# Mask matmuls of 132 columns for three of four blocks, a signed adjacency, and a ramp for ScalarE's compare, in a graph attention kernel

## The chip, the core and the metric

The kernel runs on one core of a Trainium2 chip. The metric is the device time of one execution in microseconds. A core has TensorE (matmuls, with a queue of weight loads of its own), VectorE, ScalarE and GpSimd, which run their own instruction streams and wait for each other by semaphores; SyncE issues the transfers.

## The reference, cut to what matters

A graph attention layer over 2048 nodes with 16 heads of 32 columns, then a layer norm, a product with the normalised adjacency on both sides, and a second layer norm. The change touches the attention.

```python
seq = (x @ W_seq).reshape(N, H, DH)                      # N=2048, H=16, DH=32
score1 = jnp.einsum('nhd,d->hn', seq, a1)
score2 = jnp.einsum('nhd,d->hn', seq, a2)
scores = leaky_relu(score1[:, :, None] + score2[:, None, :], 0.2)
scores = scores + (1.0 - adj)[None, :, :] * -65500.0
attn = softmax(scores, axis=-1)
hidden = jnp.einsum('hij,jhd->ihd', attn, seq).reshape(N, 512)
y = elu(hidden @ W_out + b_out)
```

## The kernel before

The exponential of a leaky ReLU of a sum a_i + b_j is one of two products of a factor of i and a factor of j, by the sign of a_i + b_j. So the kernel needs no 2048 x 2048 matrix of exponentials for a head. It needs the mask "a_i + b_j > 0 and j is a neighbour of i", one bit a place, and sums of weighted values over the mask and over the adjacency. Each head's values `vals` are 33 columns (32 and a one, for the softmax's denominator) with two weights, kind 0 and kind 1, 66 columns (`VC`) in all. fp16 is too coarse for them, so they are split in a high part (the value times 2^-7) and a low part (what is left, not scaled); `GC` = 132 columns are both. A third part of 66 columns holds kind 1, high and low, with its sign turned (`negated` for heads 1 to 15, the last step of `first_values` on GpSimd for head 0).

Masks and adjacency are bytes. The adjacency `adjT` is made once by ScalarE (`near`, L376) as fp8 of 2^-6, the byte 0x08, times the input's 0 or 1. For a head, 16 rows of 2048 mask bytes are made: ScalarE compares eleven of them (`compare`, L386: Sign into int8, so minus one, 0xFF, where the sum is positive) and VectorE five (`own_compare`, L566: the byte 0x08). `cut` (L571) takes the bitwise and with `adjT` on VectorE, for all 16. The same mask bytes are read in two types: as fp8e4 they stand for 2^-6, as fp8e5 for 2^-13, which is 2^-7 times as much. So high values with the one and low values with the other add up in the same 66 columns of PSUM.

TensorE's head (`head`, L1010 to L1053) has two passes over 16 blocks of 128 result rows (four PSUM banks, `g`, of four blocks, `i`, 128 columns apart) and 16 blocks `jb` of 128 neighbours:

- the adjacency pass, L1030: 256 matmuls of 66 columns, weights from `adjT`, values from the negated third part, into columns 33 to 98 of a block (33 to 65 the high sums of kind 1, 66 to 98 its low sums);
- the mask pass, L1045 and L1047: 512 matmuls of 66 columns, into columns 0 to 65 of a block; both matmuls of a pair load the same mask as weights.

`gate` is a one-column matmul (L990) that opens a bank or waits. The banks alternate between two halves of PSUM, the masks and values between two slots, from head to head. After the first bank of heads 1 to 12 eight matmuls of 128 columns (L912, L999) transpose a piece of another matrix for later, `S8`; head 13 has sixteen.

While TensorE works on head h, the others finish head h - 1 and prepare head h + 1. ScalarE's `late` (L392) copies the low sums of all blocks out of PSUM into `Rl`, divided by 2^7 (`VLOW`), then come eleven compares. VectorE's `finish_and_values` (L727) does, in this order: `weighted` (L675), `joined` (L700, kind 1's high sums plus `Rl`), `scaled` (L704, times a factor of i), `high` (L681, values for head h + 1), `whole` (L709, plus kind 0's sums), `rest` (L686), `inverse` (L713), `negated` (L692), `divided` (L717); then its five compares and the 16 cuts. TensorE's next mask pass waits for the semaphore `masked`, its next adjacency pass for `vals_ok` and `banks_read`. The last head is finished by groups (`last_late` L397, `last_group` L759), beside the first transposes for the output projection. Each engine runs its instructions in the order in which the code writes them.

Of the kernel before, what the change touches and what calls it, by code (L numbers as in the profile page):

```python
# [15 lines left out]
IW = CH // IPB  # L16
# [20 lines left out]
ONE8 = 8.0  # L37
ADJ1 = 2.0 ** -6
S_SCALE = 2.0 ** -5
# [17 lines left out]
def build(nc, x, x_turned, adj_turned, w_seq, a1, a2, w_out, b_out, out):  # L57
    ctx = ExitStack()
    with ctx:
# [14 lines left out]
        vals = sb("vals", [P, 2, NB, 3 * VC], fp16)  # L74
        Rl = sb("Rl", [P, NB, C], fp32)
# [21 lines left out]
        pick = sb("pick", [P, 4, P], fp16)  # L97
# [7 lines left out]
        spare = vals[:, 1, :, :].rearrange("p b c -> p (b c)")  # L105
# [20 lines left out]
        vf = vals[:, :, :, :].rearrange("p s b c -> p (s b c)")[:, 0:6 * K].bitcast(fp32)  # L126
# [10 lines left out]
        def sums(k, part):  # L137

            return psum[:, NG * k:NG * (k + 1), :].rearrange("p b (i w) -> p (b i) w", i=IPB)[:, :, part * C:(part + 1) * C]
# [46 lines left out]
        rest_ok = sem("rest_ok")  # L186
        vals_ok = sem("vals_ok")
        group_done = sem("group_done")
        low_ok = sem("low_ok")
        low_read = sem("low_read")  # L190
# [115 lines left out]
        def _(pool):  # L306
# [12 lines left out]
            def first_values(before, j0, j1):  # L319
# [3 lines left out]
                for kind in (0, 1):  # L323
# [11 lines left out]
                pool.wait_ge(built, n)  # L335
                pool.tensor_scalar(dst[:, :, GC:GC + VC].rearrange("p b (s c) -> p b s c", s=2),
                                   dst[:, :, 0:GC].rearrange("p b (s k c) -> p b s k c", s=2, k=2)[:, :, :, 1, :],
                                   -1.0, None, ALU.mult).then_inc(built, 1)

            pool.wait_ge(scal_ok, 2)  # L340
            for q in range(Q):
                j0, j1 = QCUTS[q], QCUTS[q + 1]
                pool.wait_ge(seq_ok, j1)
                pool.memset(seq[:, j0:j1, :, DH:C], 1.0).then_inc(ones_in, 1)
                pool.wait_ge(ones_in, q + 1)
                first_values(9 * q, j0, j1)
            pool.wait_ge(built, 9 * Q)
# [25 lines left out]
        def _(act):  # L373
# [10 lines left out]
            def compare(slot, t, h):  # L384

                act.activation(masks[:, slot, t, :].bitcast(i8), rows[:, 1 - slot, :], ACT.Sign,  # L386
                               bias=negb[:, t, bass.ds(h, 1)], scale=-1.0).then_inc(act_masked, 1)

            def late(k, heads):
                act.wait_ge(group_done, (heads + 1) * NG)  # L390
                act.wait_ge(low_read, heads)
                act.activation(Rl[:, :, :], sums(k, 2), ACT.Copy, scale=1.0 / VLOW).then_inc(low_ok, 1)  # L392

            def last_late(k, g):
                blocks = slice(IPB * g, IPB * (g + 1))
                act.wait_ge(group_done, H * NG + g + 1)
                act.activation(Rl[:, blocks, :], sums(k, 2)[:, blocks, :], ACT.Copy, scale=1.0 / VLOW).then_inc(low_ok, 1)  # L397
# [113 lines left out]
        def _(dve):  # L511
# [15 lines left out]
            def maximum():  # L527
# [8 lines left out]
                dve.tensor_scalar(negb[:, :, :], bcol[:, :, :], -1.0, None, ALU.mult).then_inc(prep, 1)  # L536

# [7 lines left out]
            def less_max():  # L545
# [5 lines left out]
                dve.wait_ge(prep, 1)  # L551
                dve.tensor_tensor(bcol[:, :, :], bcol[:, :, :], bm, ALU.subtract).then_inc(prep, 1)
                dve.tensor_tensor(Wt[:, :, 0, 0:H], up[:, :, :], bm, ALU.add).then_inc(prep, 1)
                dve.wait_ge(prep, 3)
# [10 lines left out]
            def own_compare(slot, t, h):  # L565
                dve.tensor_scalar(masks[:, slot, t, :], rows[:, 1 - slot, :], negb[:, t, bass.ds(h, 1)],  # L566
                                  ONE8, ALU.is_gt, ALU.mult).then_inc(dve_cmp, 1)
# [13 lines left out]
            def empties(c):  # L581

                dve.wait_ge(fill_mm, c + 1)
                dve.tensor_scalar(fill[:, c, :], pb[S_BANK + c][:, :], 0.0, ONE8, ALU.is_equal, ALU.mult)\
# [46 lines left out]
            for c in range(NG):  # L631
# [7 lines left out]
                              ALU.is_gt, ALU.mult).then_inc(prep, 1)  # L639
# [44 lines left out]
            def rest(slot, heads):  # L684
# [3 lines left out]
                                         ALU.mult, ALU.add).then_inc(rest_ok, 1)  # L688

            def negated(slot, heads):  # L690
                dve.wait_ge(rest_ok, heads)
                dve.tensor_scalar(vals[:, slot, :, GC:GC + VC].rearrange("p b (s c) -> p b s c", s=2),  # L692
                                  vals[:, slot, :, 0:GC].rearrange("p b (s k c) -> p b s k c", s=2, k=2)[:, :, :, 1, :],
                                  -1.0, None, ALU.mult).then_inc(vals_ok, 1)

            def joined(k, heads):
                dve.wait_ge(group_done, (heads + 1) * NG)
                dve.wait_ge(low_ok, heads)
                dve.wait_ge(hid_ok, heads)
                dve.tensor_tensor(Nm[:, :, :], sums(k, 1), Rl[:, :, :], ALU.add).then_inc(low_read, 1)  # L700

            def scaled(h, heads):
                dve.wait_ge(low_read, heads + 1)
                dve.tensor_tensor(Nm[:, :, :], Nm[:, :, :], up[:, :, bass.ds(h, 1)].broadcast_to((P, NB, C)),  # L704
                                  ALU.mult).then_inc(scaled_ok, 1)

            def whole(k, heads):
                dve.wait_ge(scaled_ok, heads)
                dve.tensor_tensor(Nm[:, :, :], sums(k, 0), Nm[:, :, :], ALU.add).then_inc(banks_read, 1)  # L709
# [10 lines left out]
            def values(h, slot, made):  # L720
# [4 lines left out]
                negated(slot, made)  # L725

            def finish_and_values(h, heads, slot):  # L727

                dve.wait_ge(rest_ok, heads - 1)
                weighted(h + 1)  # L730
                joined(slot, heads - 1)
                scaled(h - 1, heads - 1)
                high(slot, heads)
                whole(slot, heads - 1)
                rest(slot, heads)
                inverse(heads - 1)
                negated(slot, heads)
# [21 lines left out]
            def last_group(g, h, k):  # L759
# [3 lines left out]
                dve.wait_ge(low_ok, H + g)  # L763
                dve.wait_ge(group_done, NG + done)
                dve.tensor_tensor(Nm[:, blocks, :], sums(k, 1)[:, blocks, :], Rl[:, blocks, :], ALU.add)\
                   .then_inc(last_sums, 1)
                dve.wait_ge(last_sums, 2 * g + 1)
                dve.tensor_tensor(Nm[:, blocks, :], Nm[:, blocks, :], up[:, blocks, h:h + 1].broadcast_to((P, IPB, C)),
                                  ALU.mult).then_inc(last_sums, 1)
                dve.wait_ge(last_sums, 2 * g + 2)  # L770
                dve.tensor_tensor(Nm[:, blocks, :], sums(k, 0)[:, blocks, :], Nm[:, blocks, :], ALU.add)\
# [3 lines left out]
            scaled(H - 2, H - 1)  # L775
            whole(0, H - 1)
# [52 lines left out]
            dve.wait_ge(prep, 4)  # L829
# [50 lines left out]
        def _(pe):  # L880
# [129 lines left out]
            def head(h):  # L1010
# [9 lines left out]
                for g in range(NG):  # L1020
# [133 lines left out]
```

## Time and profile before

| | us |
|---|---|
| median of 3 runs | 803.03 (801.72 to 804.33) |
| the profiled execution | 804.7 |
| its span in the trace | 802.9 |
| TensorE busy, share of the span | 761.3, 95% |
| VectorE busy | 560.3, 70% |
| ScalarE busy | 443.8, 55% |
| GpSimd busy | 83.8, 10% |

The span is what the trace covers, from the first to the last instruction of the profiled execution. In the trace's rows PE is TensorE, PEld its weight loads, DVE VectorE, ACT ScalarE, POOL GpSimd; L1030 is line 1030 of the kernel. A duration of a matmul is its latency; many are under way at once, so what one costs is the distance from its start to the next one's.

### The profile page before, as it was taken

The page shows a single profiled execution, that of the slowest core. Times are in us where ns is not written, and L with a number is a line of the kernel's source. Part 1 is how long each engine was busy: PE and PEld are TensorE (multiplying, and loading weights), DVE is VectorE, ACT ScalarE, POOL GpSimd, SP SyncE. Part 2 cuts the span into 40 slices and gives each one's busy share as a digit, 9 for nine tenths or more (in the row PEclk, how much of TensorE's full clock was granted, in tenths as well). Part 3 has the DMA queues.
Part 4 walks back from the last instruction along what each step waited for, and adds up shares of the span by engine and source line. Part 5 has one row for each costly group of instructions (what it writes and reads, how often), then busy time and mean ns, then how long its engine had stood idle before and what let it go on. Part 6 is the DMA issues. An engine that isn't in the chain of part 4 may idle for free.

```text
span 802.9 us, 30349 instructions
## 1 busy us (share of the span) xinstructions
PE 761.3 (95%) x14102; PEld 559.4 (70%) x14102; DVE 560.3 (70%) x813; ACT 443.8 (55%) x358; POOL 83.8 (10%) x142
## 2 busy tenths in 40 slices
PE   7999539999999999999999999999989999999997
PEld 2344239999999999999999999544434444444443
DVE  3169897999999999999999982499942222153343
ACT  0676591988889988889888880255421111100000
POOL 3049410000000000000000000133300000011111
PEclk9999759999999999999999999999999999999999
DMA  7875101011111111111111001122100000011101
GB/s 289 344 312 214 54 26 57 30 56 57 42 32 43 56 57 43 44 43 44 56 56 43 17 5 69 41 65 65 42 0 1 1 0 1 1 53 39 40 32 47
DMA packets 20058, 50.57 MB, mean 63 GB/s; under 512 B 2336, under 2 KB 2336, under 8 KB 17888
## 3 DMA queue, kind: packets, MB, share of 16 engines
q1 hardware_dynamic: 19936, 48.67, 17.0%
q8 instruction: 110, 1.80, 0.9%
q14 instruction: 12, 0.10, 0.0%
HBM read 44.34 MB, written 4.33 MB: 61 GB/s over the span
## 4 chain that ended last, share of the span: by engine, by line
PE 85%; DVE 11%; issue 1%; DMA 1%; ACT 1%; SPq 0%; POOL 0%; POOLq 0%; DVEq 0%
PE pb L1095 26%; PE pb L1030 16%; PE pb L1047 16%; PE pb L1045 16%; PE pb L894 6%; PE pb L1065 2%; DVE S L562 2%; DVE seq L820 1%; DVE stats L795 1%; DVE rows L807 1%; DVE rows L791 1%; DVE rows L805 1%; DMA seq<-in_x_turned 1%; DVE adjT L592 1%; PE pb L912 1%
## 5 line engine op out<-in xcount | busy, mean ns | idle before, releaser
L386 ACT ACTIVATE big<-rows,negb 128x2048 int8<-128x2048 f32 x171 | 325.3, 1990 | 0.0
L1047 PE MATMUL pb<-vals,big 128*128 128x66 f16 x4096 | 256.4, 193 | 0.0
L1045 PE MATMUL pb<-vals,big 128*128 128x66 f16 x4096 | 256.3, 192 | 0.0
L1045 PEld LDWEIGHTS pb<-vals,big 128*128 128x128 fp8e4 x4096 | 253.8, 97 | 0.0
L1047 PEld LDWEIGHTS pb<-vals,big 128*128 128x128 fp8e5 x4096 | 253.5, 96 | 0.0
L571 DVE TENSOR_TENSOR big<-big,adjT 128x512 uint32<-128x512 uint32 x240 | 151.8, 685 | 0.8 <-ACT big L386 0.8
L1030 PE MATMUL pb<-vals,adjT 128*128 128x66 f16 x4096 | 133.9, 196 | 0.1
L1030 PEld LDWEIGHTS pb<-vals,adjT 128*128 128x128 fp8e4 x4096 | 131.9, 99 | 0.5 <-issue 0.4
L1095 PE MATMUL pb<-big,S 128*128 128x512 f16 x512 | 112.5, 383 | 2.7 <-ACT big L479 2.7
L1095 PE MATMUL pb<-big,adjT 128*128 128x512 f16 x512 | 110.7, 379 | 0.0
L566 DVE TENSOR_SCALAR big<-rows,negb 128x2048 uint8<-128x2048 f32 x85 | 109.0, 1289 | 2.0 <-DMA rows<-a_rows 2.0
L1095 PEld LDWEIGHTS pb<-big,S 128*128 128x128 fp8e4 x512 | 50.4, 99 | 64.9 <-ACT big L479 3.5
L1095 PEld LDWEIGHTS pb<-big,adjT 128*128 128x128 fp8e4 x512 | 50.1, 98 | 60.4
L500 ACT ACTIVATE rows<-pb 128x512 f32<-128x512 f32 x32 | 19.0, 596 | 105.9 <-PE pb L1095 105.9
L894 PE MATMUL pb<-rows,seq 128*128 128x512 f32 x128 | 61.8, 632 | 6.8 <-DMA rows<-in_L_gnn_W_seq 4.2
L1065 PE MATMUL pb<-big,vals 128*128 128x512 f32 x128 | 58.5, 599 | 1.8 <-ACT vals L463 1.5
L479 ACT ACTIVATE big<-rows 128x512 f16<-128x512 f32 x32 | 19.9, 622 | 72.6 <-DVE rows L815 72.6
L844 DVE TENSOR_TENSOR rows<-pb,rows 128x512 f32<-128x512 f32 x16 | 11.1, 692 | 70.2 <-PE pb L1095 66.6
L356 POOL TENSOR_SCALAR vals<-vals 128x512 f32<-128x512 f32 x16 | 11.3, 709 | 392.4 <-DMA vals<-in_x 391.6
L894 PEld LDWEIGHTS pb<-rows,seq 128*128 128x128 f32 x128 | 24.6, 202 | 36.8 <-issue 25.9
L376 ACT ACTIVATE adjT<-big 128x2048 fp8e4<-128x2048 f32 x16 | 30.6, 1916 | 26.1 <-DMA big<-in_adj_turned 26.1
L392 ACT ACTIVATE Rl<-pb 128x528 f32<-128x528 f32 x15 | 9.2, 611 | 58.7 <-PE pb L1047 58.7
(113 smaller groups left out, 563.4 us busy)
## 6 DMA issues: line engine op xcount, KB each, us to landing
big<-in_adj_turned SPq DMA_DIRECT2D x16, 1024.0 KB, 8.6
rows<-a_rows SPq DMA_DIRECT2D x64, 256.0 KB, 3.2
vals<-in_x SPq DMA_DIRECT2D x16, 256.0 KB, 2.5
out<-vals SPq DMA_DIRECT2D x16, 256.0 KB, 2.0
seq<-in_x_turned SPq DMA_DIRECT2D x3, 1024.0 KB, 12.6
rows<-in_L_gnn_W_seq SPq DMA_DIRECT2D x4, 256.0 KB, 4.4
big<-in_L_gnn_W_out SPq DMA_DIRECT2D x1, 1024.0 KB, 5.1
seq<-in_x_turned SPq DMA_DIRECT2D x2, 256.0 KB, 5.4
```

The costliest lines, as they stand in the source:

```text
L376: act.activation(adjT[:, b, :].bitcast(fp8), stage[:, b % NST, :], ACT.Copy, scale=ADJ1, accum_out=rsum[:, b:b + 1], saturate=False).then_ ...
L386: act.activation(masks[:, slot, t, :].bitcast(i8), rows[:, 1 - slot, :], ACT.Sign, bias=negb[:, t, bass.ds(h, 1)], scale=-1.0).then_inc(ac ...
L479: act.activation(dst, t3[:, n % 2, :], ACT.Copy, scale=LOW).then_inc(part_ok, 1)
L500: act.activation(t2[:, n % 2, :], pb[bank_of(n) + 1][:, :], ACT.Copy, scale=1.0 / LOW)\
L566: dve.tensor_scalar(masks[:, slot, t, :], rows[:, 1 - slot, :], negb[:, t, bass.ds(h, 1)], ONE8, ALU.is_gt, ALU.mult).then_inc(dve_cmp, 1)
L571: dve.tensor_tensor(m, m, adjT[:, t, :].bitcast(u32), ALU.bitwise_and).then_inc(masked, 1)
L894: last = pe.matmul(bank[:, :], xT[:, b, k, :], W[:, k, :], start=(k == 0), stop=(k == KB - 1))
L1030: pe.matmul(bank[:, i * IW + C:i * IW + C + VC], adjT[:, jb, ib * P:(ib + 1) * P].bitcast(fp8), vals[:, k, jb, GC:GC + VC], start=False, s ...
L1045: pe.matmul(bank[:, i * IW:i * IW + VC], mask.bitcast(fp8), vals[:, k, jb, 0:VC], start=False, stop=False, skip_group_check=True)
L1047: last = pe.matmul(bank[:, i * IW:i * IW + VC], mask.bitcast(fp8w), vals[:, k, jb, VC:GC], start=False, stop=(jb == NB - 1), skip_group_ch ...
L1065: last = pe.matmul(pb[2 + b % 2][:, :], hT[:, b % 2, k, :], WO[:, k, :], start=(k == 0), stop=(k == KB - 1))
L1095: last = pe.matmul(pb[bank_of(n) + s][:, :], left[:, jb, b * P:(b + 1) * P].bitcast(fp8), right[:, jb, s, :], start=(jb == 0), stop=(jb == ...
```

## The change

- **Wide mask matmuls.** In the first three blocks of a bank (`WIDE` = 3) one matmul of 132 columns with the mask as fp8e4 takes the place of the pair: high values into columns 0 to 65 of the block, low values into columns 66 to 131. Blocks now stand 132 columns apart (`IW` = `GC`). The fourth block keeps the pair and the old columns, since 4 x 132 columns are more than the 512 of a bank.
- **The adjacency bytes carry the sign.** `ADJ1` is -2^-6 (0x88). The bitwise and with 0x08 or 0x7F still gives 0x08, so masks stay positive. The adjacency pass reads kind 1 of the high and of the low part out of the 132 columns themselves, as two runs of 33 that stand 66 apart, and writes two such runs (two adjoining ones in the fourth block). The third part of `vals`, `negated` and the last step of `first_values` go; scale factors that hold the adjacency's unit change sign.
- **ScalarE's compare** is Relu of 2^40 (a + b) into int8, which is clipped to 127 (0x7F) or 0. Its bias is 2^40 b, made once by one more VectorE operation into `steepb`.
- **Low sums apart.** `late` copies 66 columns for each wide block, and in a second instruction 33 for each fourth block. `joined` adds kind 1's low sums, and a new step `lows` adds kind 0's after the scaling, for the wide blocks. `last_late` and `last_group` change alike.
- The small tensors that lay in `vals` now lie in one tensor `room` with it.

```diff
-ONE8 = 8.0
-ADJ1 = 2.0 ** -6
-S_SCALE = 2.0 ** -5
+MASK8 = 8.0
+ADJ8 = 136.0
+ADJ1 = -2.0 ** -6
+S_SCALE = -2.0 ** -5
+STEEP = 2.0 ** 40
...
-                act.activation(masks[:, slot, t, :].bitcast(i8), rows[:, 1 - slot, :], ACT.Sign,
-                               bias=negb[:, t, bass.ds(h, 1)], scale=-1.0).then_inc(act_masked, 1)
+                act.activation(masks[:, slot, t, :].bitcast(i8), rows[:, 1 - slot, :], ACT.Relu,
+                               bias=steepb[:, t, bass.ds(h, 1)], scale=STEEP).then_inc(act_masked, 1)
...
-                act.activation(Rl[:, :, :], sums(k, 2), ACT.Copy, scale=1.0 / VLOW).then_inc(low_ok, 1)
+                act.activation(by_bank(Rl[:, :, :])[:, :, 0:WIDE, :], wide_low(k), ACT.Copy, scale=1.0 / VLOW).then_inc(low_ok, 1)
+                act.activation(by_bank(Rl[:, :, :])[:, :, WIDE, C:VC], last_low(k), ACT.Copy, scale=1.0 / VLOW).then_inc(low_ok, 1)
...
+                dve.tensor_scalar(steepb[:, :, :], bcol[:, :, :], STEEP, None, ALU.mult).then_inc(prep, 1)
...
+            def lows(heads):
+                dve.wait_ge(scaled_ok, heads)
+                wide = by_bank(Nm[:, :, :])[:, :, 0:WIDE, :]
+                dve.tensor_tensor(wide, wide, by_bank(Rl[:, :, 0:C])[:, :, 0:WIDE, :], ALU.add).then_inc(low_read, 1)
...
+                        at = i * IW
+                        if i < WIDE:
+                            into = bank[:, at:at + GC].rearrange("p (s c) -> p s c", s=2)[:, :, C:VC]
+                        else:
+                            into = bank[:, at + C:at + C + VC].rearrange("p (s c) -> p s c", s=2)
                         for jb in range(NB):
-                            pe.matmul(bank[:, i * IW + C:i * IW + C + VC],
-                                      adjT[:, jb, ib * P:(ib + 1) * P].bitcast(fp8),
-                                      vals[:, k, jb, GC:GC + VC], start=False, stop=False, skip_group_check=True)
+                            pe.matmul(into, adjT[:, jb, ib * P:(ib + 1) * P].bitcast(fp8),
+                                      vals[:, k, jb, 0:GC].rearrange("p (s c) -> p s c", s=2)[:, :, C:VC],
+                                      start=False, stop=False, skip_group_check=True)
...
-                            pe.matmul(bank[:, i * IW:i * IW + VC], mask.bitcast(fp8), vals[:, k, jb, 0:VC],
-                                      start=False, stop=False, skip_group_check=True)
-                            last = pe.matmul(bank[:, i * IW:i * IW + VC], mask.bitcast(fp8w), vals[:, k, jb, VC:GC],
-                                             start=False, stop=(jb == NB - 1), skip_group_check=True)
+                            if i < WIDE:
+                                last = pe.matmul(bank[:, i * IW:i * IW + GC], mask.bitcast(fp8), vals[:, k, jb, 0:GC],
+                                                 start=False, stop=(jb == NB - 1), skip_group_check=True)
+                            else:
+                                pe.matmul(bank[:, i * IW:i * IW + VC], mask.bitcast(fp8), vals[:, k, jb, 0:VC],
+                                          start=False, stop=False, skip_group_check=True)
+                                last = pe.matmul(bank[:, i * IW:i * IW + VC], mask.bitcast(fp8w), vals[:, k, jb, VC:GC],
+                                                 start=False, stop=(jb == NB - 1), skip_group_check=True)
```

VectorE's instructions where the sums of one head are finished and the values of the next are made, before the change:

```order
53 L675 TENSOR_TENSOR Wt<-seq,vv 128x1056
54 L700 TENSOR_TENSOR Nm<-pb,Rl 128x528
55 L704 TENSOR_TENSOR Nm<-Nm,up 128x528
56 L681 TENSOR_SCALAR vals<-Wt 128x16x66
57 L709 TENSOR_TENSOR Nm<-pb,Nm 128x528
58 L686 SCALAR_TENSOR_TENSOR vals<-vals,Wt 128x16x66
59 L713 RECIPROCAL recip<-Nm 128x16
60 L692 TENSOR_SCALAR vals<-vals 128x16x66
61 L717 TENSOR_TENSOR seq<-Nm,recip 128x16x32
```

and after it, where `room` stands for the values:

```order
53 L687 TENSOR_TENSOR Wt<-seq,vv 128x1056
54 L705 TENSOR_TENSOR Nm<-pb,Rl 128x528
55 L693 TENSOR_SCALAR room<-Wt 128x16x66
56 L709 TENSOR_TENSOR Nm<-Nm,up 128x528
57 L698 SCALAR_TENSOR_TENSOR room<-room,Wt 128x16x66
58 L715 TENSOR_TENSOR Nm<-Nm,Rl 128x4x99
59 L719 TENSOR_TENSOR Nm<-pb,Nm 128x528
60 L723 RECIPROCAL recip<-Nm 128x16
61 L727 TENSOR_TENSOR seq<-Nm,recip 128x16x32
```

The high and the remaining values each moved ahead by one step, an addition of 4 x 99 elements came in, the negation went, and the last four steps now stand without another between them.

TensorE's instructions at the start of a bank in the mask pass, after the change; before it the rows were pairs of L1045 and L1047 of 128x66 all through:

```order
98 L1069 MATMUL pb<-room,big 128x66
99 L1003 MATMUL pb<-adjT 128x1
100 L1064 MATMUL pb<-room,big 128x132 x48
101 L1067 MATMUL pb<-room,big 128x66
102 L1069 MATMUL pb<-room,big 128x66
```

48 wide matmuls stand where 96 short ones stood, and 16 pairs follow.

## Rows read from the trace of the kernel before

**Rows 1.** Page, busy time in us (share of the span) xinstructions.

```profile
PE 761.3 (95%) x14102; PEld 559.4 (70%) x14102; DVE 560.3 (70%) x813; ACT 443.8 (55%) x358; POOL 83.8 (10%) x142
```

**Rows 2.** Page, the chain of work that ended last, shares of the span by line.

```profile
PE pb L1095 26%; PE pb L1030 16%; PE pb L1047 16%; PE pb L1045 16%; PE pb L894 6%; PE pb L1065 2%; DVE S L562 2%; DVE seq L820 1%; DVE stats L795 1%; DVE rows L807 1%; DVE rows L791 1%; DVE rows L805 1%; DMA seq<-in_x_turned 1%; DVE adjT L592 1%; PE pb L912 1%
```

**Rows 3.** Windows of heads 2, 13 and 14: us, busy of each engine, granted clock, DMA.

```profile
164.87:189.17 24.30, 24.30 (x787) 24.30 (x784) 22.89 (x32) 21.43 (x12) 0.00 (x0) 1.00 0.15 48
432.77:457.77 25.00, 25.00 (x799) 25.00 (x796) 24.08 (x34) 21.43 (x12) 0.00 (x0) 1.00 0.13 41
457.77:481.63 23.86, 23.86 (x779) 23.86 (x776) 20.61 (x29) 21.43 (x12) 0.00 (x0) 1.00 0.02 5
```

**Rows 4.** Chain in order of time, head 14: start us, us, what.

```profile
457.77 2.01 PE pb L1030 x64
...
465.84 0.05 PE pb L1045
```

**Rows 5.** TensorE timeline in head 3: start us, us, engine, line, operation.

```profile
201.05 0.38 PE L912 MATMUL pb<-ident,S 128*128 128x128 fp8e4 x4
201.27 0.39 PE L999 MATMUL pb<-ident,S 128*128 128x128 fp8e4 x4
201.49 0.19 PE L1045 MATMUL pb<-vals,big 128*128 128x66 f16 x1
```

**Rows 6.** VectorE timeline, first adjacency product: start us, us [idle before].

```profile
624.57 0.69 DVE L844 TENSOR_TENSOR rows<-pb,rows 128x512 f32<-128x512 f32 x1 [4.91 <-PE pb L1095]
...
631.47 0.69 DVE L844 TENSOR_TENSOR rows<-pb,rows 128x512 f32<-128x512 f32 x1 [4.91 <-PE pb L1095]
```

**Rows 7.** TensorE timeline near the start.

```profile
29.46 3.64 PE L935 MATMUL pb<-seq,vals 128*32 128x512 f32 x32
...
39.00 1.88 PE L894 MATMUL pb<-rows,seq 128*128 128x512 f32 x4
```

**Rows 8.** Lines by form: xcount | busy us, mean ns | idle before.

```profile
L1045 PEld LDWEIGHTS pb<-vals,big 128*128 128x128 fp8e4 x4096 | 253.8, 97 | 0.0
...
L397 ACT ACTIVATE Rl<-pb 128x132 f32<-128x132 f32 x4 | 1.1, 281 | 22.6 <-PE pb L1047 22.6
```

**Rows 9.** VectorE timeline, finishing head 3 and after.

```profile
214.23 0.71 DVE L700 TENSOR_TENSOR Nm<-pb,Rl 128x528 f32<-128x528 f32 x1 [1.32 <-PE pb L1047]
214.97 0.71 DVE L704 TENSOR_TENSOR Nm<-Nm,up 128x528 f32<-128x528 f32 x1
215.60 0.70 DVE L681 TENSOR_SCALAR vals<-Wt 128x1056 f16<-128x1056 f32 x1
...
218.00 0.25 DVE L713 RECIPROCAL recip<-Nm 128x16 f32<-128x16 f32 x1
218.17 0.41 DVE L692 TENSOR_SCALAR vals<-vals 128x1056 f16<-128x1056 f16 x1
218.50 0.68 DVE L717 TENSOR_TENSOR seq<-Nm,recip 128x512 f32<-128x512 f32 x1
219.09 1.28 DVE L566 TENSOR_SCALAR big<-rows,negb 128x2048 uint8<-128x2048 f32 x1
...
235.90 1.25 DVE L675 TENSOR_TENSOR Wt<-seq,vv 128x1056 f32<-128x1056 f32 x1
238.62 0.71 DVE L700 TENSOR_TENSOR Nm<-pb,Rl 128x528 f32<-128x528 f32 x1 [1.46 <-PE pb L1047]
```

**Rows 10.** ScalarE timeline of the same stretch.

```profile
213.53 0.61 ACT L392 ACTIVATE Rl<-pb 128x528 f32<-128x528 f32 x1 [2.81 <-PE pb L1047]
214.04 20.93 ACT L386 ACTIVATE big<-rows,negb 128x2048 int8<-128x2048 f32 x11
```

**Rows 11.** ScalarE timeline, end of the heads.

```profile
506.11 0.87 ACT L463 ACTIVATE vals<-pb 128x384 f32<-128x384 f32 x2
512.28 0.45 ACT L463 ACTIVATE vals<-pb 128x128 f32<-128x128 f32 x2 [5.30 <-PE pb L1060]
```

**Rows 12.** VectorE timeline near the start.

```profile
39.20 0.28 DVE L541 TENSOR_REDUCE top<-pb 16x1 f32<-16x128 f32 x1 [0.25 <-PE pb L949]
```

More of the change, by code:

```diff
@@ L15 @@
 GC = 2 * VC
-IW = CH // IPB
+IW = GC
+WIDE = IPB - 1
 NACT = 11
@@ L73, in build @@
         rows = sb("rows", [P, 2, N], fp32)
-        vals = sb("vals", [P, 2, NB, 3 * VC], fp16)
-        Rl = sb("Rl", [P, NB, C], fp32)
+        room = sb("room", [P, 6336], fp16)
+        Rl = sb("Rl", [P, NB, VC], fp32)
         Nm = sb("Nm", [P, NB, C], fp32)
@@ L103, in build @@
         stage = big[:, 0:32 * K].bitcast(fp32).rearrange("p (s n) -> p s n", s=NST)
-        spare = vals[:, 1, :, :].rearrange("p b c -> p (b c)")
+        VN = NB * GC
+        vals = room[:, 0:2 * VN].rearrange("p (s b c) -> p s b c", s=2, b=NB)
+        spare = room[:, VN:]
+        pick = room[:, 4608:5120].rearrange("p (c n) -> p c n", c=4)
+        steepb = room[:, 5120:5632].bitcast(fp32).rearrange("p (b h) -> p b h", b=NB)
         fill = spare[:, 0:N // 2].bitcast(u8).rearrange("p (c n) -> p c n", c=NG)
@@ L125, in build @@
         t3 = rf[:, 3072:4096].rearrange("p (s n) -> p s n", s=2)
-        vf = vals[:, :, :, :].rearrange("p s b c -> p (s b c)")[:, 0:6 * K].bitcast(fp32)
+        vf = room[:, 0:6 * K].bitcast(fp32)
         hT = vf[:, 0:1024].rearrange("p (s k n) -> p s k n", s=2, k=KB)
@@ L724, in values @@
                 rest(slot, made)
-                negated(slot, made)
             def finish_and_values(h, heads, slot):
-                dve.wait_ge(rest_ok, heads - 1)
+                dve.wait_ge(vals_ok, heads)
                 weighted(h + 1)
                 joined(slot, heads - 1)
+                high(slot, heads)
                 scaled(h - 1, heads - 1)
-                high(slot, heads)
+                rest(slot, heads)
+                lows(heads - 1)
                 whole(slot, heads - 1)
-                rest(slot, heads)
                 inverse(heads - 1)
-                negated(slot, heads)
                 divided(h - 1, heads - 1)
@@ L762, in last_group @@
                 done = NG * h + g + 1
-                dve.wait_ge(low_ok, H + g)
+                dve.wait_ge(low_ok, 2 * (H + g))
                 dve.wait_ge(group_done, NG + done)
-                dve.tensor_tensor(Nm[:, blocks, :], sums(k, 1)[:, blocks, :], Rl[:, blocks, :], ALU.add)\
+                dve.tensor_tensor(Nm[:, blocks, :], sums(k, 1)[:, g, :, :], Rl[:, blocks, C:VC], ALU.add)\
                    .then_inc(last_sums, 1)
-                dve.wait_ge(last_sums, 2 * g + 1)
+                dve.wait_ge(last_sums, 3 * g + 1)
                 dve.tensor_tensor(Nm[:, blocks, :], Nm[:, blocks, :], up[:, blocks, h:h + 1].broadcast_to((P, IPB, C)),
                                   ALU.mult).then_inc(last_sums, 1)
-                dve.wait_ge(last_sums, 2 * g + 2)
-                dve.tensor_tensor(Nm[:, blocks, :], sums(k, 0)[:, blocks, :], Nm[:, blocks, :], ALU.add)\
+                dve.wait_ge(last_sums, 3 * g + 2)
+                wide = slice(IPB * g, IPB * g + WIDE)
+                dve.tensor_tensor(Nm[:, wide, :], Nm[:, wide, :], Rl[:, wide, 0:C], ALU.add).then_inc(last_sums, 1)
+                dve.wait_ge(last_sums, 3 * g + 3)
+                dve.tensor_tensor(Nm[:, blocks, :], sums(k, 0)[:, g, :, :], Nm[:, blocks, :], ALU.add)\
                    .then_inc(last_ok, 1)
@@ L775, in _ @@
             scaled(H - 2, H - 1)
+            lows(H - 1)
             whole(0, H - 1)
```

52 lines of the change are left out of this document (24 added, 28 removed).

## The prediction

> **What bounds the kernel now.** I read the busy shares first: TensorE is busy for 95% of the span, the next engine for 70% [rows 1]. A share over the whole span says little about one stage, so next comes the chain of work that ended last, by line: the three lines of the head loop (L1030, L1045, L1047) make 48% of it, and the other large line, L1095, belongs to the products at the end, which this change leaves alone [rows 2]. Then the windows of single heads: in each of them TensorE is busy for the whole width at a granted clock of 1.00 (2.4 GHz), while VectorE works 22.89 of 24.30 us and ScalarE 21.43 [rows 3]. So a head costs what TensorE's instruction stream costs, and the question has two halves: what the stream becomes, and whether VectorE, which has only 1.4 us of room, still fits under it.
>
> **TensorE's stream.** Prices are spacings from one start to the next; the durations in the rows are latencies of a pipeline. Head 14 has nothing in it but the 768 matmuls of 66 columns and five one-column gates. Its adjacency pass runs from 457.77 to 465.84, 8.07 us for 256 matmuls and four gates, and the rest of its 23.86 us is the mask pass, 15.79 us [rows 3, 4]. Less some 0.03 us for its gate this is 15.76 / 512 = 30.8 ns a matmul, 3.3 ns above 66 / 2.4 = 27.5 ns of columns. No matmul of 132 columns is in the trace, so I bracket it. Below: eight matmuls of 128 columns, each with weights of its own, run from 201.05 to 201.49, 55 ns each with 10 ns of rounding in the total, against 53.3 ns of columns [rows 5]. Above: 32 matmuls of 512 columns take one period of the first adjacency product, 6.90 us or 215.6 ns each, 2.3 ns above their columns [rows 6]. Both say a fixed cost of about 2.4 ns once the columns are many. 132 / 2.4 + 2.4 = 57.4 ns is the value taken; with the 3.3 ns of the short ones it would be 58.3 ns, with the 1.7 ns of [rows 5] 56.7 ns. A pair of 66 costs 61.6 ns now. Each of the three wide blocks of four has 16 x 4 = 64 pairs a head, 192 in all, so the gain is 192 x 4.2 = 0.81 us a head and 16 x 0.81 = 12.9 us (10.1 us and 15.1 us at the ends). That is little for a third of the mask pass's instructions gone: what goes is the fixed cost of an instruction, and no column goes.
>
> A rule speaks against this step. The Trainium skill, "TensorE: Matmul & The Clock Gate", section "Back-to-back issue gap", gives about 81 ns a matmul at 128 columns for a sustained stream in which each matmul has its own weight load. By it the wide matmul would cost at least 81 ns and the head stage would lose some 3072 x 19 ns = 60 us; the 55 ns of [rows 5] don't agree with it, and the trace decides.
>
> **The adjacency pass** keeps its 256 matmuls of 66 columns, but reads and, in three blocks of four, writes them as two runs of 33 with 33 left out between them. No such matmul is in the trace. I take no cost, since the columns streamed are as many, and bound it from below at nothing (nothing in it becomes less). From above I bound it by the fixed costs of another instruction, below in the rivals. The nearest row is L935, whose moving operand has four runs of 128: 32 of its instructions take 3.64 us, 114 ns each for a quarter of the array's columns, so 455 ns for four side by side, and L894, in one run, takes 1.88 us for four, 470 ns at most [rows 7]. Runs four times as long prove little for runs of 33, and both kinds have a plain output.
>
> **ScalarE.** The compare's Relu has the same form as the Sign (2048 elements, a bias per partition): 20.93 us for eleven [rows 10], no change taken. The evacuation becomes 792 elements and then 132. The short one has a row, 0.28 us [rows 8]. The present one has 528 in 0.61 us [rows 10]; (0.61 - 0.28) / 396 = 0.83 ns an element, so 792 cost 0.83 us. VectorE's first sum starts 0.70 us after the evacuation's start now [rows 9, 10], 0.09 us after its end, and will start 0.83 + 0.28 - 0.1 of overlap + 0.09 = 1.1 us after. ScalarE's head goes from 21.4 to about 21.9 us, under TensorE's 23.5: hidden. If that cover were gone it would cost 0.4 us a head.
>
> **VectorE.** Gone is the negation, 0.33 us from start to start. New is one addition of 396 elements: from 0.71 us for 528 and about 1.04 ns an element less for the missing 132, some 0.57 us. The order also changes: independent steps stood between the dependent ones, and now low sums, whole sums, inverse and division follow on one another. A dependent step starts 0.74 us after one of 528 elements, an independent one 0.63 us [rows 9]. By these spacings the stretch from the first sum to the next compare takes 0.63 + 0.62 + 0.63 + 1.16 + 0.60 + 0.74 + 0.29 + 0.59 = 5.26 us, where it takes 219.09 - 214.23 = 4.86 us now. VectorE's cycle, 22.92 us from the first sum (214.23) to the end of the next weighting (235.90 + 1.25), becomes 23.3 us. TensorE's head becomes 24.30 - 0.81 = 23.5 us. So VectorE's 1.46 us of waiting at 238.62 shrinks to 0.2 us. It still keeps up, except in head 13, where its 24.08 us [rows 3] and 0.4 more stand against 25.00 - 0.81 = 24.2. And where it falls behind, TensorE does not feel it at once: a head's masks are complete when the next weighting starts, at 235.90, and the mask pass that needs them starts after the next head's adjacency pass, at about 237.9 + 8.07 = 246.0. Some 10 us of lag must build up first. A cost below nothing is excluded here, since no wait on VectorE holds TensorE.
>
> **Small terms.** Behind the last group ScalarE has one more evacuation and a longer one (0.28 + 0.06 us) ahead of the copy at 506.11, which lies on the path: +0.3 us. VectorE's own additions there run beside the projection; TensorE asks for the last quarter's columns only before 512.28 [rows 11]. The added 256-element scaling near the start is at most 0.7 us by the 1056-element row [rows 9], and 0.25 us of idle stood before L541 [rows 12]; taken as 0.05 us, bounds 0 and 0.45. GpSimd makes five operations fewer, ahead of a TensorE start that waits for VectorE.
>
> **Sum.** 804.7 us (the profiled execution, span 802.9 and 1.8 around it) - 12.9 + 0.3 = 792.1 us. The median of the runs is 803.03, 1.7 below that execution, so the forecast is 790.4 us. About 0.3% is what a measurement of this kernel can tell from no change.
>
> **Rivals.** *A, split runs cost.* Each adjacency matmul pays for its second run. If a run costs what a short matmul costs above its columns, 3.3 ns, the 4096 of them lose 13.5 us and the time is 804 us, no change. If it is paid on the reading and on the writing side, 27 us: 817.5 us, slower. It decides from 12.6 / 4096 = 3.1 ns. For it: no row shows such a run. Against: the streaming rate is a column a cycle in every row. The Trainium skill, "PSUM — Partial Sum Buffer", section "Specifications (TRN2)", says that any non-contiguous access pattern slows matmuls significantly; no row here shows one, which is why this rival is not dropped.
> *B, VectorE becomes the bound.* If the three operations on the new four-dimensional patterns took twice their 0.71 us, its cycle would be 25.4 us; 14 cycles each 1.9 us behind TensorE are 27 us, less 10 us of lag that is free: 790.4 + 17 = 807.4 us. Against: the patterns keep the runs of 33 that are read now.
> *C, the wide matmul waits for its own weights.* At the weight load's 97 ns [rows 8] it would cost 35 ns more than a pair, 3072 x 35 = 109 us more than now, 912 us. Against: the loads of [rows 5] hide at 55 ns.
> *D, part of the gain only.* The fixed cost stays 3.3 ns and split runs cost a nanosecond: 790.4 + 2.8 + 4.1 = 797 us.
>
> **How the numbers follow.** Forecast, with its own range 788.5 to 793.5: 0.72. D (793.5 to 800.5): 0.13. A without a change 0.04 and A slower 0.06. B 0.03. C 0.01; 0.01 for a gain beyond 788. Faster by over 0.3% (below 800.6) 0.86, within 0.3% 0.04, slower 0.10. The range 788.5 to 797 leaves out A, B, C and the far part of D.
>
> **What would show it.** Right: the adjacency pass keeps 2.01 us per 64 matmuls; the mask pass of an undisturbed head takes 15.0 us; heads with a transposed pair start every 23.5 us, TensorE busy throughout; the first sum starts 1.1 us after the evacuation's start; VectorE works 23.3 us a head. Wrong: a first pass over 2.2 us per 64 (A), TensorE waiting at the gate of the mask pass (B), wide matmuls over 62 ns apart (C).

## The result, and the profile after

| | us |
|---|---|
| before, median of 20 runs | 803.89 (801.72 to 805.86) |
| after, median of 20 runs | 800.5 (797.86 to 803.53) |
| ratio after to before | 0.9958, 95% interval 0.9947 to 0.997 |
| profiled execution of after; its span | 797.86; 795.9 |

The kernel became 3.4 us faster, where 12.6 us were forecast, and the time lies above the range of 788.5 to 797. The profiled execution is the fastest of the 20. It must not be set against the profiled one of before without care: its head loop starts at 112.05 us and not at 114.31, with nothing in the change that would explain it; over the profiled executions of this case the loop starts anywhere between 112 and 117 us, and why was not looked for. So the two are compared from there on.

The page of after, busy times and the chain by line:

```profile
PE 753.8 (95%) x11030; PEld 552.9 (69%) x11030; DVE 566.1 (71%) x818; ACT 450.1 (57%) x377; POOL 78.5 (10%) x137
PE pb L1117 26%; PE pb L1064 23%; PE pb L1048 17%; PE pb L907 6%; PE pb L1069 4%; PE pb L1067 4%; PE pb L1087 2%; DVE S L574 2%; DVE seq L833 1%; DVE stats L808 1%; DVE rows L820 1%; DVE rows L804 1%; DVE rows L818 1%; DMA seq<-in_x_turned 1%; DVE adjT L604 1%
```

Against [rows 1] 3072 matmuls went and TensorE's busy time fell by 7.5 us only. The chain still runs through its lines: L1064 is the wide matmul, L1067 and L1069 the pairs of the fourth block, L1048 the adjacency pass. The windows of heads 2, 13 and 14, columns as in [rows 3]:

```profile
161.20:185.18 23.98, 23.98 (x595) 23.98 (x592) 23.30 (x33) 21.81 (x13) 0.00 (x0) 1.00 0.17 47
425.16:449.81 24.65, 24.65 (x607) 24.65 (x604) 23.80 (x35) 21.81 (x13) 0.00 (x0) 1.00 0.14 45
449.81:473.35 23.54, 23.54 (x587) 23.54 (x584) 22.18 (x31) 21.82 (x13) 0.00 (x0) 1.00 0.01 4
```

Each head is 0.32 to 0.35 us shorter, where 0.81 was forecast. TensorE is busy for the full width of each and at a clock of 1.00, so nothing holds it: its own stream is dearer than I priced it. VectorE works 23.30 us, as forecast, and still fits. The chain in order of time, heads 14 and 15:

```profile
449.97 2.05 PE pb L1048 x64
...
458.18 2.83 PE pb L1064 x48
...
462.03 2.81 PE pb L1064 x48
...
465.85 2.81 PE pb L1064 x48
...
473.51 2.05 PE pb L1048 x64
...
477.62 1.86 PE pb L1048 x58
479.47 1.50 issue
480.97 0.36 PE pb L1048 x6
```

48 wide matmuls take 2.81 us, 58.5 ns each, not 57.4. From 462.03 to 465.85 a bank's mask work takes 3.82 us, so its 16 short pairs take 1.01 us, 63.1 ns a pair, where [rows 3, 4] had 61.6. The adjacency pass takes 2.05 us per 64 and had 2.01 in [rows 4]. And in the last head TensorE stands still for 1.50 us, "issue", that is for nothing that the profile shows. These are four small losses. The experiments below bear on all of them.

The other two engines, VectorE and then ScalarE, where head 1 is finished:

```profile
160.67 1.25 DVE L687 TENSOR_TENSOR Wt<-seq,vv 128x1056 f32<-128x1056 f32 x1
162.50 0.71 DVE L705 TENSOR_TENSOR Nm<-pb,Rl 128x528 f32<-128x528 f32 x1 [0.58 <-issue]
...
165.52 0.56 DVE L715 TENSOR_TENSOR Nm<-Nm,Rl 128x396 f32<-128x396 f32 x1
...
167.76 1.28 DVE L578 TENSOR_SCALAR big<-rows,negb 128x2048 uint8<-128x2048 f32 x1
```

```profile
161.40 0.83 ACT L402 ACTIVATE Rl<-pb 128x792 f32<-128x792 f32 x1 [2.09 <-PE pb L1069]
162.13 0.28 ACT L403 ACTIVATE Rl<-pb 128x132 f32<-128x132 f32 x1
162.29 20.93 ACT L396 ACTIVATE big<-rows,room 128x2048 int8<-128x2048 f32 x11
```

The stretch from the first sum to the next compare is 167.76 - 162.50 = 5.26 us, the evacuation 0.83 and 0.28 us, the first sum 1.10 us after its start, and eleven compares take 20.93 us with Relu as with Sign. All of this is as it was priced, to 0.01 us.

### The profile page after: what moved, and what is told of

The parts are those of the page before. It is cut to its first block, busy times and chain, and to the rows that moved or that the text cites. A ratio compares the mean times of both kernels' runs of the same rounds, so it can differ in the third digit from the quotient of the medians.

```text
span 795.9 us, 24224 instructions
## 1 busy us (share of the span) xinstructions
PE 753.8 (95%) x11030; PEld 552.9 (69%) x11030; DVE 566.1 (71%) x818; ACT 450.1 (57%) x377; POOL 78.5 (10%) x137
## 4 chain that ended last, share of the span: by engine, by line
PE 85%; DVE 11%; issue 2%; DMA 1%; ACT 1%; SPq 0%; POOL 0%; POOLq 0%; DVEq 0%
PE pb L1117 26%; PE pb L1064 23%; PE pb L1048 17%; PE pb L907 6%; PE pb L1069 4%; PE pb L1067 4%; PE pb L1087 2%; DVE S L574 2%; DVE seq L833 1%; DVE stats L808 1%; DVE rows L820 1%; DVE rows L804 1%; DVE rows L818 1%; DMA seq<-in_x_turned 1%; DVE adjT L604 1%
## 5 line engine op out<-in xcount | busy, mean ns | idle before, releaser
L396 ACT ACTIVATE big<-rows,room 128x2048 int8<-128x2048 f32 x171 | 325.3, 1995 | 0.0
L1064 PE MATMUL pb<-room,big 128*128 128x132 f16 x3072 | 190.1, 220 | 0.0
L1064 PEld LDWEIGHTS pb<-room,big 128*128 128x128 fp8e4 x3072 | 180.7, 97 | 0.0
L1048 PE MATMUL pb<-room,adjT 128*128 128x66 f16 x4096 | 135.4, 196 | 1.5 <-issue 1.5
L1048 PEld LDWEIGHTS pb<-room,adjT 128*128 128x128 fp8e4 x4096 | 133.6, 98 | 1.7 <-issue 1.6
L1069 PE MATMUL pb<-room,big 128*128 128x66 f16 x1024 | 73.5, 193 | 0.0
L1067 PE MATMUL pb<-room,big 128*128 128x66 f16 x1024 | 73.3, 192 | 0.0
L1067 PEld LDWEIGHTS pb<-room,big 128*128 128x128 fp8e4 x1024 | 69.0, 98 | 0.0
L1069 PEld LDWEIGHTS pb<-room,big 128*128 128x128 fp8e5 x1024 | 67.2, 97 | 0.0
L1087 PE MATMUL pb<-big,room 128*128 128x512 f32 x128 | 58.5, 599 | 1.9 <-ACT room L474 1.7
L366 POOL TENSOR_SCALAR room<-room 128x512 f32<-128x512 f32 x16 | 11.3, 705 | 387.4 <-DMA room<-in_x 386.7
```

The costliest lines, as they stand in the source:

```text
L1048: pe.matmul(into, adjT[:, jb, ib * P:(ib + 1) * P].bitcast(fp8), vals[:, k, jb, 0:GC].rearrange("p (s c) -> p s c", s=2)[:, :, C:VC], star ...
L1064: last = pe.matmul(bank[:, i * IW:i * IW + GC], mask.bitcast(fp8), vals[:, k, jb, 0:GC], start=False, stop=(jb == NB - 1), skip_group_chec ...
L1067: pe.matmul(bank[:, i * IW:i * IW + VC], mask.bitcast(fp8), vals[:, k, jb, 0:VC], start=False, stop=False, skip_group_check=True)
L1069: last = pe.matmul(bank[:, i * IW:i * IW + VC], mask.bitcast(fp8w), vals[:, k, jb, VC:GC], start=False, stop=(jb == NB - 1), skip_group_ch ...
L1087: last = pe.matmul(pb[2 + b % 2][:, :], hT[:, b % 2, k, :], WO[:, k, :], start=(k == 0), stop=(k == KB - 1))
```

## The experiments

The medians below stand beside 803.3 to 804.1 us for the kernel before on the same chip; ratios are to that. Edits are to the changed kernel unless said.

**1. What is the width worth?** `pairs`:

```diff
-last = pe.matmul(bank[:, i * IW:i * IW + GC], mask.bitcast(fp8), vals[:, k, jb, 0:GC], ...)
+pe.matmul(bank[:, i * IW:i * IW + VC], mask.bitcast(fp8), vals[:, k, jb, 0:VC], ...)
+last = pe.matmul(bank[:, i * IW + VC:i * IW + GC], mask.bitcast(fp8), vals[:, k, jb, VC:GC], ...)
```

> The changed kernel with each wide matmul made two of 66 columns again, high and low values both with the mask as fp8e4 into the same 132 columns; all else stays as changed. It shows what the width alone is worth. Theory 1: a pair costs 63.6 ns as the pairs of the fourth block do now, because of the rows' addresses, so 192 x 5.1 = 1.0 us a head is lost, about 816 us. Theory 2: a pair costs 61.6 ns as before the change, 0.6 us a head, about 810 us.

811.92 us, 1.0104 (1.0087 to 1.0121). So the width gives 811.92 - 800.5 = 11.4 us, close to what I had promised, but the rest of the change takes 8 us of it away: the kernel with the change and without its wide matmul is slower than the one before by that much. The time lies between the two expectations, and nearer to 810. But the price of a pair in its trace is that of the first, higher expectation:

```profile
469.75 2.05 PE pb L1048 x64
...
488.05 2.05 PE pb L1048 x64
```

The mask pass of head 14 runs from 471.80 to 488.05 us, 16.25 us for 256 pairs and a gate, 63.3 ns a pair where the kernel before has 61.6. That is 256 x 1.7 ns = 0.44 us a head, and the adjacency pass takes 0.13 us more (463.60 to 471.80, 8.20 us against 8.07): 16 x 0.57 = 9.1 us, enough for the 8 us by which this kernel is slower than the one before.

**2. The distance of the rows.** `p136`; the room of the tensor has space for it.

```diff
-        VN = NB * GC
+        VN = NB * PV      # PV = 136
```

> The changed kernel with the rows of values (one block of 128 neighbours each) 136 instead of 132 fp16 elements apart, so that every row starts at a multiple of 16 bytes; now every second one starts 8 bytes past one. Theory 1 (a matmul whose values start off a 16-byte boundary costs more): the wide matmuls go from 58.5 ns to about 56.7 ns (48 of them in 2.72 us instead of 2.81), the short pairs from 63.6 to about 62.0 ns, the adjacency pass from 2.05 to about 1.96 us per 64; together some 0.8 us a head, 13 us, about 788 us. Theory 2 (132 columns have a larger fixed cost than I took, whatever the address): 58.5 ns stay, and the time stays at 800 us.

795.05 us, 0.99 (0.9883 to 0.9916). The chain of this run:

```profile
462.77 2.76 PE pb L1065 x48
466.52 2.76 PE pb L1065 x48
470.28 2.03 PE pb L1049 x64
```

2.76 / 48 = 57.5 ns, against my 57.4: with padded rows the price of the prediction is right. Neither 2.72 us nor 788 us came, so theory 1 had the place and not the size.

**3. The same with 140.** `p140` puts 280 bytes between rows, so every second row again starts 8 bytes past a multiple of 16.

> The changed kernel with rows of values 140 elements (280 bytes) apart: wider apart than 136, but again every second row starts 8 bytes past a multiple of 16. Theory 1: as the changed kernel, wide matmuls 58.5 ns (2.81 us per 48), about 800 us. If it is the distance of the rows or the place of the tensor and not the start modulo 16: as with 136, 57.5 ns, 795 us.

795.68 us, 0.991 (0.9878 to 0.9942):

```profile
468.20 2.76 PE pb L1065 x48
471.96 2.05 PE pb L1049 x64
```

Theory 1 falls: half of the rows start off the boundary and the wide matmuls still take 57.5 ns. What 136 and 140 share, and 132 lacks, is a gap between the end of one row and the start of the next.

**4. Fewer columns, same rows.** `w128`, the wide matmul cut to 128 columns (`0:P` in place of `0:GC`, reading and writing).

> The changed kernel with the wide matmul cut to its first 128 columns; the last four low sums of kind 0 are left out. Theory 1: only the 1.7 ns of four columns go, since the rows still start at the same addresses: 56.8 ns on average, 2.73 us per 48. Theory 2, in the form that a width above 128 costs a step: about 55.7 ns as the 128-column transposes do, 2.67 us per 48.

793.58 us, 0.9885 (0.9868 to 0.9901):

```profile
463.50 2.68 PE pb L1064 x48
```

2.68 / 48 = 55.8 ns, 2.5 ns above 53.3. Four columns are worth 1.7 ns and 2.7 went. That excludes theory 1 too (2.73 us) and fits both a step past 128 columns and the gap, since 128 of 132 columns read leave 8 bytes unread; the 57.5 ns of runs 2 and 3 at 132 columns exclude the step.

**5. The same addresses in another order.** `order2` takes the even blocks of neighbours first in the mask pass.

```diff
-                        for jb in range(NB):
+                        for jb in (*range(0, NB, 2), *range(1, NB, 2)):
                             mask = masks[:, slot, jb, ib * P:(ib + 1) * P]
```

> The changed kernel whose mask pass takes the even blocks of 128 neighbours first and then the odd ones; every address, width and distance of rows stays. The runs with rows of 272 and of 280 bytes ended the theory of the start modulo 16, since with 280 half of the rows still start 8 bytes off and the wide matmuls took 57.5 ns all the same. Theory 3: it costs when a matmul reads on where the last one stopped, since rows of 264 bytes adjoin without a gap, and rows of 272 and 280 bytes, or 256 bytes read of 264, leave one. Then wide matmuls fall to 57.5 ns (2.76 us per 48) and the time to about 797 us. Theory 4 (the distance of 264 bytes itself, in whatever order): they stay at 58.5 ns, 2.81 us per 48, 800.5 us.

794.88 us, 0.9884 (0.9861 to 0.9906). Its chain and the windows of its heads 2 and 14:

```profile
466.16 2.76 PE pb L1064 x48
```

```profile
165.43:189.11 23.68, 23.68 (x595) 23.68 (x592) 23.31 (x33) 21.81 (x13) 0.00 (x0) 1.00 0.15 48
450.26:473.49 23.23, 23.23 (x587) 23.23 (x584) 22.41 (x31) 21.81 (x13) 0.00 (x0) 1.00 0.01 4
```

With every address, width and row distance as in the changed kernel, 2.81 us became 2.76 and a head is 0.3 us shorter. By this run alone the order in which the masks are loaded as weights could also be meant, since it changed too; runs 2 and 3 leave that order and gave the same 2.76 us. So it is the sequence of the values: where wide matmuls read on at the byte at which the last one stopped, they cost 1.0 ns more each. How the two reads get in each other's way the trace does not show. By the windows the heads give 16 x 0.30 = 4.8 us, near the wide matmuls' 3072 x 1.0 ns = 3.1 us and the short pairs' 1024 x 1.1 ns = 1.1 us; the medians fell by 5.6 us, and that of these four runs is uncertain by some 2 us.

**6. The three parts of the old rows.** `balign` is the kernel before with each 66-column part padded to 72.

```diff
-        vals = sb("vals", [P, 2, NB, 3 * VC], fp16)
+        vals = sb("vals", [P, 2, NB, 3 * PT], fp16)      # PT = 72
```

> The kernel before the change with each of the three 66-column parts of a row of values padded to 72 fp16 elements, so that every part of every row starts at a multiple of 16 bytes; nothing else differs. Theory 1 (start addresses off a 16-byte boundary cost): matmuls of 66 columns go from 30.8 and 31.7 ns to about 29.2 ns in both passes, TensorE's head from 24.3 to about 22.9 us, with VectorE's 22.9 us just under it; about 20 us less than before, 783 us, and so faster than the changed kernel. Theory 2 (no effect of addresses): 804 us.

801.55 us, 0.998 (0.996 to 1.0), none of the 20 us:

```profile
456.67 2.02 PE pb L1031 x64
...
480.45 2.02 PE pb L1031 x64
```

The adjacency pass gains nothing from aligned parts, 2.02 us per 64 against 2.01; there the values of one matmul and the next did not adjoin before either. In the mask pass the two halves of a pair did, and the padding parts them. It became a little shorter: a head without transposes lasts 23.78 us (456.67 to 480.45) where it lasted 23.86, and its mask pass takes 15.70 us and not 15.79, some 0.4 ns less a pair. Over 16 heads that is 1.3 us; the median fell by 1.8 us, with an interval that reaches to 1.0. The 3.3 to 4 ns that matmuls of 66 columns cost above their columns thus have, but for some 0.2 ns, another cause, which is open.

**7. The adjacency pass: two runs.** `plain` reads and writes 66 adjoining columns; `readsplit` and `writesplit` have two runs on one side each, reading and writing. In all three one low part is wrong or left out.

```diff
-into = bank[:, at:at + GC].rearrange("p (s c) -> p s c", s=2)[:, :, C:VC]
+into = bank[:, at + C:at + C + VC]
...
-vals[:, k, jb, 0:GC].rearrange("p (s c) -> p s c", s=2)[:, :, C:VC],
+vals[:, k, jb, C:C + VC],
```

> The changed kernel with the adjacency pass reading 66 adjoining columns (33 to 98, kind 1's high and kind 0's low values) and writing 66 adjoining ones; kind 1's low sums over the adjacency are left out and a wrong low part is taken in. If the two runs of 33 cost, the pass falls from 2.05 us per 64 to 2.01 or less, some 3 us in all, about 797 us. If the addresses of the rows cost, it stays at 2.05 us, since the rows stay where they are.

> The changed kernel whose adjacency pass reads two runs of 33, as now, but writes 66 adjoining columns in every block (kind 1's low sums over the adjacency land in the columns of kind 0 in the wide blocks, so one part is wrong). Two runs on both sides take 2.05 us per 64, one run on both sides 2.01 us. If the reading side costs, 2.05 stays; if the writing side costs, 2.01.

> The reverse: the adjacency pass reads 66 adjoining columns (kind 1's high and kind 0's low values, so one part is wrong) and writes two runs of 33 in the wide blocks. If the writing side costs, 2.05 us per 64; if the reading side costs, 2.01 us.

`plain` took 796.54 us, 0.9925 (0.9904 to 0.9945); the others have one execution each, 801.39 and 795.23 us. The adjacency pass of `plain`, of `readsplit` and of `writesplit`:

```profile
447.49 2.00 PE pb L1048 x64
```

```profile
478.95 2.06 PE pb L1048 x64
```

```profile
470.77 2.00 PE pb L1048 x64
```

Two runs on the reading side cost 0.06 us per 64 matmuls, 0.9 ns each, or 256 x 0.9 ns = 0.2 us a head; on the writing side they cost nothing. The lengths of the heads say the same: 23.77 us in `plain` and in `writesplit`, 24.03 in `readsplit`. With rows 136 elements apart the price is smaller, since two runs on both sides take 2.03 us per 64 there (`p136`); why was not looked for. The row for `plain` also shows 2.00 us where the kernel before had 2.01.

**8. The gap in the last head.** `wolate`:

```diff
-            sp.wait_ge(group_done, NG * H)
+            sp.wait_ge(group_done, NG * H + 1)
             sp.dma_start(WO, w_out.rearrange("(k p) n -> p k n", p=P)).then_inc(wo_in, 16)
```

> The changed kernel with the 1 MB load of the output weights issued one group of matmuls later, when TensorE is in the mask pass of the last head and no longer in its adjacency pass. In the changed kernel TensorE stands still for 1.7 us in that adjacency pass with nothing to wait for, and did not before. If its instructions come late because they share the transfer engines with that load, the gap goes and the time falls by 1 to 2 us, to about 799 us. If the gap has another cause it stays, at 800.5 us.

797.68 us, 0.9924 (0.9898 to 0.995). In the changed kernel SyncE issues the load just as the last head begins, and the gap comes 5.9 us later:

```profile
473.54 0.39 SPq L306 DMA_DIRECT2D big<-in_L_gnn_W_out  x1
```

The chain of `wolate` has no gap there, 8.21 us for the whole pass:

```profile
475.80 2.05 PE pb L1048 x64
...
484.01 2.83 PE pb L1064 x48
```

Only the time of this load and of the 256 KB load of the bias right behind it was changed, so the early loads make the gap. The trace also shows by what way. The page has an instruction queue on the same transfer engines, before and after:

```profile
q8 instruction: 110, 1.80, 0.9%
q8 instruction: 86, 1.41, 0.7%
```

24 transfers of 16 KB went with 3072 matmuls and their weight loads, so TensorE's instructions come over it. What the transfer engines moved, in GB/s, in `after` from 470 to 485 us (slices of 0.375 us) and in the kernel before from 480 to 492 us (0.3 us):

```profile
GB/s 44 0 0 0 0 0 0 0 0 0 0 0 55 33 191 415 399 399 415 311 404 426 344 131 0 5 11 0 0 0 0 0 44 0 0 0 0 0 0 0
GB/s 0 0 0 0 0 55 0 0 0 14 0 109 396 375 382 423 416 403 396 423 417 382 232 55 0 0 0 0 0 0 0 0 0 0 0 55 0 0 0 0
```

A single 44 or 55 is one transfer of instructions, and the block of some 400 is the load. Before, one comes at 481.6 us, 1 us ahead of the load, and the next right behind it at 487.0. After, one comes at 470.2 us, 4 us ahead of the load, and the next only at the end of the load: the instruction queue moves nothing from 473 to 478.3 us and one transfer from there to 481. TensorE stops at 479.47. So the load held up the next instructions, and in the kernel before TensorE had just been given enough of them. That the transfer waited for the load is read off these times and was not tried by itself. All profiled executions with a wide matmul and the early load have such a gap, from 1.50 to 1.86 us; `wolate`, `joinlow` and `p136wo` with the later loads have none, and neither have the kernel before and `pairs`, whose streams have more instructions and meet the load at another point.

**9. Versions to keep.** `joinlow` has rows of 136, the low half stored with kind 1 first so that the adjacency pass has one run in all blocks, and the later load; `p136wo` has only the first and the last.

```diff
-VN = NB * GC
+VN = NB * PV      # PV = 136; joinlow and p136wo
+dve.scalar_tensor_tensor(vals[:, slot, :, GC - C * (c + 1):GC - C * c], ...)            # joinlow, c in 0, 1
+back = bass.AP(psum, (NG * k + g) * CH + i * IW + C, [[8 * CH, P], [-C, 2], [1, C]])     # joinlow, fourth block
```

> The changed kernel with three edits: rows 136 elements apart; the low half stored with kind 1 ahead of kind 0, so that the adjacency pass reads and writes 66 adjoining columns in all blocks (the fourth block's second mask matmul writes its two runs in reverse order, VectorE makes the low values in two instructions); and the output weights loaded one group later. It computes all of the reference. By the earlier runs: 795.0 us with 136, less 0.6 ns x 4096 = 2.6 us for the adjoining runs, less 1 to 2 us for the gap: about 791 us. If runs in the other places cost as much as they save: 793 to 795 us.

> The changed kernel with rows 136 elements apart and the output weights loaded one group later, nothing else. The two gains seen one by one should add: 795.0 us less the 2.0 us gap in the last head, about 793 us. If the joined runs of the other version are what made 792.5, this is 794 to 795.

`joinlow` 792.5 us, 0.9853 (0.982 to 0.9887); `p136wo` **789.89 us, 0.983 (0.9802 to 0.9858)**, the fastest, 1.7% under the kernel before and computing all of the reference. It came out under its expectation of 793. One by one the two gains were 5.4 and 2.8 us, together 10.6 us against the changed kernel's 800.5. By the traces they account for 7.3 us: a head with transposes takes 23.62 us for 23.98, 16 x 0.36 = 5.8 us, and the gap of 1.5 us is gone. The two profiled executions differ by 7.6 us; what makes the rest of the 10.6 us between the medians is open. The one run in `joinlow`'s adjacency pass saves little beside it, and reversed runs are written in the fourth block; it isn't worth its edits. Its adjacency pass, and then that of `p136wo`:

```profile
449.11 2.01 PE pb L1050 x64
```

```profile
444.55 2.03 PE pb L1049 x64
```

## Why the prediction was wrong

**What bounds the kernel: right.** TensorE's stream set the head in every version: it waits for no other engine within the heads, and its busy time equals the window in each one shown.

**TensorE's stream, the term that was mis-sized.** The step was "57.4 ns is the value taken", by rows of matmuls whose values don't adjoin those of the matmul before. It measured 58.5 ns, so 3072 x 1.1 ns = 3.4 us of the gain are missing, and even the upper bound, 58.3 ns, lay below. The 57.4 ns was right for a wide matmul as such (57.5 in `p136`, `p140` and `order2`), so the 58.3 ns of rival D came near the result by another cause than the one it named, a fixed cost that stays at 3.3 ns. What I left out is that the change also removes the third part of each row: rows of 396 bytes, of which 264 were read in the mask pass, became rows of 264 bytes read whole, and consecutive wide matmuls now read on without a gap. I had costed the lost third part as one VectorE instruction less and never as a change of addresses.

**The pairs of the fourth block** I had taken as unchanged. They went from 61.6 to 63.1 ns, 1024 x 1.5 = 1.5 us. In `p136` a bank's mask work takes 466.52 - 462.77 = 3.75 us, 2.76 wide and 0.99 for 16 pairs, 61.9 ns: the same cause.

**The adjacency pass, "I take no cost".** In head 14 it takes 8.21 us (449.97 to 458.18) where it took 8.07, so it cost 16 x 0.14 = 2.2 us, or 1.5 us by the busy times of the two lines (135.4 against 133.9 us). This is rival D's price of split runs with half of its assumed nanosecond. D's 797 us was the nearest of the rivals' times and its range ended at 800.5, but that the result lies there is luck: a good part of the loss comes from what no rival names, the addresses and the gap. The rule of the Trainium skill that stood beside rival A, in "PSUM — Partial Sum Buffer", section "Specifications (TRN2)", that a non-contiguous access pattern slows matmuls significantly, is not borne out here: two runs written to PSUM cost nothing measurable (2.00 us in `writesplit`), and the slowing on the reading side is 3%. Rival A's 3.3 or 6.6 ns a matmul did not come.

**The gap**, 1.5 us, was in no step. It comes with a load that the edit does not touch: the moment at which the load runs stayed tied to the last head, and the edit moved the points at which TensorE's instructions are fetched.

**The sum.** The mask pass of head 14 was to take 15.0 us and takes 473.51 - 458.18 = 15.33; the 0.35 us that are missing from 0.81 make 5.6 us over 16 heads, of which the two prices above explain 3.4 + 1.5 us and 0.7 us stay open. 12.9 - 5.6 - 2.2 - 1.5 = 3.6 us, and the medians differ by 3.4 us, of which the interval leaves 2.4 to 4.3. The head loops of the two profiled executions differ by more, 391.4 - 386.7 = 4.7 us (from 114.31 to 505.72, and from 112.05 to 498.73). The rest of that lies in head 0, which lasted 26.07 us before and 25.20 after, and in two heads of before that are 0.2 and 0.3 us longer than their neighbours; head 0 varies between 25.0 and 26.1 us over the profiled executions, and why was not looked for.

**ScalarE, VectorE: right**, each term to 0.1 us (ScalarE 21.81 us a head for 21.9), with one exception in the waits: VectorE waits 0.58 us at 162.50 and not 0.2, since the head stayed longer than forecast. In head 13 it falls behind as forecast, 24.57 us from one first sum to the next (426.53 to 451.10) with no wait between, where 24.5 were expected, and TensorE does not feel it. Rivals B and C did not occur.

**The small terms.** The tail was to cost 0.3 us on the path and cost nothing. The chain of before at this place, and then that of after:

```profile
505.72 0.37 PE pb L1060 x3
506.11 0.50 ACT vals L463
506.61 0.14 issue
506.75 5.39 PE pb L1065 x12
```

```profile
498.76 0.34 ACT Rl L407
499.10 0.08 ACT Rl L408
499.18 0.43 ACT room L474
499.62 0.14 issue
499.75 5.39 PE pb L1087 x12
```

From the first row to the first projection matmul it is 1.03 us before (505.72 to 506.75) and 0.99 us after (498.76 to 499.75). Before, the copy waited for three transposes of 0.37 us; after, the longer evacuation fills that same wait. I had read "lies on the path" off the copy and not what the copy waited for.

## What to carry to other kernels

When an edit drops or moves a part of a buffer, list the addresses that each remaining reader sees from one instruction to the next, and not only its width: here eight bytes of padding a row, which cost no instruction, gave back more than the change had brought by itself. When a stream of instructions changes, look at what else moves over the transfer engines where its instructions are fetched; the later load took away a gap of 1.5 us (2.8 us by the medians), and both together turn 0.4% into 1.7%.

## What the runs showed of the hardware that I had not expected

- A 132-column matmul that reads on directly behind the last one's values makes the mean 58.5 ns; with a gap of 8 or 16 bytes, or in an order without such neighbours, it is 57.5 ns. For these matmuls the start address modulo 16 bytes doesn't matter (runs 2, 3 and 5).
- Values read in two runs of 33 fp16 elements from rows of 264 bytes cost 0.9 ns a matmul, results written in two runs of 33 cost nothing (2.06 and 2.00 us per 64).
- A matmul of 66 columns has 3.3 ns above its columns, one of 128 or 132 columns 2.5 ns (55.8 and 57.5 ns). Padding changed the former by 0.2 ns at most (run 6).
- A 1 MB load can stop TensorE for 1.5 to 1.9 us without any wait in its program (1.50 us "issue"). The instructions come in transfers of 16 KB over the same transfer engines: where one landed 1 us ahead of the load nothing was lost, and where the last came 4 us ahead of it TensorE ran dry.
